# Four PSUM banks in place of two for the first twelve folding steps of the latent query weights

## The chip, the cores and the metric

The kernel runs on all eight cores of one Trainium2 chip. Each core takes four of the 32 sequences (256 tokens), and the cores exchange nothing. The time is that of the device in microseconds, taken on the slowest core.

## The reference

The reference is a decoder of two layers, each with three sublayers, and a layer norm after every residual addition. Of the second layer's cross attention, in which the change lies, this is what matters:

```
q_hk   = (x @ Wq.T).reshape(B, S, H, K)                 # H = 16 heads, K = 128
q_big  = rope(einsum('bshk,hkq->bshq', q_hk, w_kc_q))   # 192 per head
q_r    = einsum('bshq,hqr->bhsr', q_big, W_qr)          # 64 per head
k_r    = einsum('bld,hdr->bhlr', rope(kv_c), W_kr)
attn   = softmax(einsum('bhsr,bhlr->bhsl', q_r, k_r))
ctx    = einsum('bhsd,hkd->bhsk', einsum('bhsl,bld->bhsd', attn, kv_r), w_kc_kv)
out    = ctx (heads side by side) @ Wo.T
```

The sublayer ahead of it is a grouped self attention (32 heads in 8 groups, scores, softmax, values, output projection), and ahead of that stands a mixture of eight experts. Behind it comes a feed-forward sublayer with ternary weights.

## The kernel before, in words

Every engine runs its own instruction stream, written out sublayer by sublayer, and semaphores tie the streams together. Inside a sublayer the work is a software pipeline: `pipelined` (L112) goes through units, and at each unit issues a list of stages, each with its own lag. `soft_pe`, `soft_act`, `soft_dve` and `soft_pool` build these lists for the softmax attentions; the kind `self1` is the grouped self attention, with four units (two pairs of sequences, two parts each).

The latent attention needs products of weights that do not depend on the data: per head `Wq` by `w_kc_q` (kind `q`, 16 steps, one a head), `w_kc_kv` by `Wo` (kind `o`, 8 steps) and `W_qr` by `W_kr` (kind `s`, 8 steps). This is the folding: 32 steps, numbered 0 to 31, laid between the stages of the grouped self attention. `FOLD_TURNS` (L1634) says how many go into each of the seven turns and at which of two places: steps 0 to 3 in the first unit, 4 to 9 in the second, 10 to 13 in the third, 14 to 17 in the fourth, and so on. In TensorE's list the first place stands behind `turn`, the second at the end.

A step of kind `q` has three parts, in three engines:

- `fold_pe` (L1651): TensorE waits for the bank and multiplies into it. The program has two matmuls a step; each is two instructions in the trace, so L1663 shows four of 128x192.
- `fold_act` (L1689): ScalarE copies the product from PSUM into `mid_r`, rounded to the fp32r type (L1699), the high part.
- `fold_dve` (L1701): VectorE subtracts that copy from the product, still in PSUM, and writes the low part (L1713). Only then is the bank free. It adds one to `fold.dve`.

Steps alternate between banks 4 and 5 (`FOLD_BANKS`, L1633), and step n waits for `fold.dve` to reach n - 1 (L1660). Steps of kind `q` read two pieces of the latent weights that are loaded during the mixture of experts; the other two pieces are requested at its end (L2111, L2112).

Around the folding, in TensorE's order: `project` for pair 0 (L769), steps 0 to 9, `scores` of unit 0 (an opening matmul at L810, then L819), `project` for pair 1 and `project_values` (L788), steps 10 to 13, `scores` of unit 1, `turn` of unit 0 (transposes of the exponentials into banks 2 and 3, L841), steps 14 and 15, `values` of unit 0 (L880), steps 16 and 17 (kind `o`, L1675). On ScalarE: copies of queries and keys (L987, L990), copies of steps 0 to 9, of queries and keys again, of steps 10 and 11, the exponential of unit 0 (L1015, with a load of its table ahead of it), copies of steps 12 and 13. On VectorE: steps 0 to 9, maxima and subtraction of unit 0 (L1088, L1095), steps 10 and 11, values' bias (L1182), steps 12 and 13. GpSimd spreads the keys of a pair behind the copy of its keys (L1271). `scores` needs them; `turn` needs the exponential. Matmuls of `keep_warm` (L736, L739) compute nothing that is used. The score banks of this sublayer are 0 and 1; its projections use banks 6 and 7.

Of the kernel before, what the change touches and what calls it, by code (L numbers as in the profile page):

```python
# [37 lines left out]
def named(**fields):  # L38

    return namedtuple("Named", fields)(**fields)  # L40
# [80 lines left out]
def wait_done(eng, sem, unit, times=1):  # L121

    eng.wait_ge(sem.sem, sem.base + (unit + 1) * times)


def wait_freed(eng, sem, unit, back, times=1):

    if isinstance(unit, int) and unit < back:
        return
    eng.wait_ge(sem.sem, sem.base + (unit + 1 - back) * times)  # L130
# [6 lines left out]
def decoder(nc, dram, out):  # L137

    with ExitStack() as ctx:
# [3 lines left out]
        def signals_of(prefix, names):  # L143
            return {n: Signal(ctx.enter_context(nc.semaphore(f"{prefix}_{n}"))) for n in names.split()}
# [29 lines left out]
        ps = ctx.enter_context(nc.psum_tensor("ps", [P, 8, 512], F32))  # L174
# [480 lines left out]
        def at(L, i, k):  # L655

            return 2 * L.upp * i + k, k % 2, 2 * i + k // L.upp, k // L.upp, k % L.upp
# [78 lines left out]
        def keep_warm(bank, n):  # L736

            for _ in range(n):
                nc.tensor.matmul(ps[:, bank, :], ident_bf[:, :], causal[:, :], start=True, stop=True)  # L739

        def soft_pe(L):

            s, pe = L.s, nc.tensor
# [85 lines left out]
            def turn(i, k):  # L829

                u, us, p, slot, a = at(L, i, k)
                if not L.kind == "self1":
                    wait_freed(pe, s.ptc0, u, 1)
                    keep_warm(2, {"cross": (6, 2), "self0": (2, 2), "latent": (8, 0)}[L.kind][u])
                else:
                    wait_freed(pe, s.avT, u, 2)
                wait_done(pe, s.normed if L.kind == "latent" else s.exped, u)
                for half, copied, full in ((0, s.ptc0, s.pt0), (1, s.ptc1, s.pt1)):
                    wait_freed(pe, copied, u, 1)
                    for n in range(4):  # L840
                        mm = pe.transpose(ps[:, 2 + half, n * P:(n + 1) * P], sd[:, us, (4 * half + n) * P:(4 * half + n + 1) * P],  # L841
                                          T.ident)
                    mm.then_inc(full.sem, 1)
# [95 lines left out]
            if L.kind == "latent":  # L939
                run(pe, L, [(turn, g.turn), (scores, g.scores), (project_out, g.out), (latent_values, g.turn)])  # L940
                return
            stages = [(scores, g.scores)] + ([(project, g.project)] if L.kind == "self1" else []) + ([(project_values, g.values_in)] if L.kind != "cross" else [])
            stages += [(turn, g.turn)] + (fold_stage(fold_pe, 0) if L.kind == "self1" else []) + [(turn_heads, g.out)]
            stages += [(values, g.turn), (project_out, g.out)]
            stages += [(turn_x, g.turn_x)] + (fold_stage(fold_pe, 1) if L.kind == "self1" else [(project, g.project)])
            run(pe, L, stages)

# [129 lines left out]
        def soft_dve(L):  # L1077
# [139 lines left out]
            if not L.norm:  # L1217
                stages += [(post(lambda p, slot: dve_scale_rms(L, p, slot)), g.out + 2),
                           (post(lambda p, slot: dve_mean_square(L, p, slot)), g.out + 1)]
            stages += [(top, g.scores), (below_top, g.scores)]  # L1220
            stages += ([(copy_pt, g.turn)] if L.kind in ("cross", "self0") else []) + (fold_stage(fold_dve, 0) if L.kind == "self1" else [])
            stages += [(post(add), g.out), (inverse_sum, g.scores)] if L.kind == "latent" else [(divide_heads, g.turn), (post(add), g.out)]
            if L.kind == "cross":
# [5 lines left out]
            if L.kind == "self1":  # L1229
                stages += [(spread_v, g.values_in), (post(lambda p, slot: dve_low_x(L, p, slot)), g.turn_x)] + fold_stage(fold_dve, 1)  # L1230
# [386 lines left out]
        def norm_act():  # L1617

            for n in range(PAIRS // 2):
# [4 lines left out]
        fold = named(**signals_of("fold", "psum act dve kv"), low=Signal(lin.s.low.sem, PAIRS),  # L1624
                     x_high=Signal(lin.s.kb.sem, PAIRS), x_low=Signal(lin.s.vb.sem, PAIRS))
# [4 lines left out]
        fold_s_full = big[:, 4096:8192].rearrange("p (g x n c) -> p g x n c", g=4, x=2, n=4)  # L1630
        TILE_PAIRS = [(0, 0), (1, 0), (1, 1), (2, 1)]
        steps = [("q", h) for h in range(H1)] + [("o", n) for n in range(8)] + [("s", n) for n in range(8)]
        FOLD_BANKS = (4, 5)  # L1633
        FOLD_TURNS = [(2, 2), (3, 3), (2, 2), (2, 2), (2, 2), (2, 2), (3, 3)]  # L1634

        def fold_stage(do, place):
# [14 lines left out]
        def fold_pe(n):  # L1651

            pe = nc.tensor
            kind, at0 = steps[n]
            bank = ps[:, FOLD_BANKS[n % 2], :]
            if at0 == 0:
                for load in {"q": (ld.latent_q, ld.latent_kq), "o": (ld.latent_o,), "s": (ld.latent_s,)}[kind]:
                    pe.wait_ge(load.sem, 16)
            if n >= 2:
                pe.wait_ge(fold.dve.sem, n - 1)  # L1660
            if kind == "q":
                for kc in range(KC):
                    mm = pe.matmul(bank[:, kc * QC:(kc + 1) * QC], lw.wq[:, at0 * D + kc * P:at0 * D + (kc + 1) * P],  # L1663
                                   lw.wkcq[:, at0 * QC:(at0 + 1) * QC], start=True, stop=True)
            elif kind == "s":
                g, x = at0 // 2, at0 % 2
                for m, (t, pair) in enumerate(TILE_PAIRS):
                    row = x * H1 * QH + (3 * g + t) * P
                    mm = pe.matmul(bank[:, m * P:(m + 1) * P], lw.wqr[0:KV, row:row + P],  # L1669
                                   lw.wkr[0:KV, (4 * g + 2 * pair) * KV:(4 * g + 2 * pair + 2) * KV], start=True, stop=True)  # L1670
            else:
                c, hp = at0 // 4, at0 % 4
                for x in range(2):
                    h = 2 * (2 * hp + x) + c
                    mm = pe.matmul(bank[64 * x:64 * x + 64, 0:D], lw.wkckv[:, h * KV:(h + 1) * KV], lw.wo[:, h * D:(h + 1) * D],  # L1675
                                   start=True, stop=True)
            mm.then_inc(fold.psum.sem, 1)

        def fold_places(n):

            kind, at0 = steps[n]
            bank = ps[:, FOLD_BANKS[n % 2], :]
            if kind == "q":
                parts = [mid_r[:, a * 6144:(a + 1) * 6144].rearrange("p (k x n) -> p k x n", k=KC, x=2)[:, :, :, at0 * QH:(at0 + 1) * QH]
                         for a in range(2)]
                return parts, bank[:, 0:KC * QC].rearrange("p (k x n) -> p k x n", k=KC, x=2)
            return [o_parts[:, a, at0] for a in range(2)], bank[:, 0:D]

        def fold_act(n):  # L1689

            act = nc.scalar
            kind, at0 = steps[n]
            if kind == "s":
                act.wait_ge(fold.dve.sem, n + 1)
                act.activation(fold_s[0][:, at0 // 2, at0 % 2], fold_s_full[:, at0 // 2, at0 % 2], ACT.Copy).then_inc(fold.act.sem, 1)
            else:
                parts, full = fold_places(n)
                act.wait_ge(fold.psum.sem, n + 1)
                act.activation(parts[0], full, ACT.Copy).then_inc(fold.act.sem, 1)  # L1699

        def fold_dve(n):  # L1701

            dve = nc.vector
            kind, at0 = steps[n]
            if kind == "s":
                dve.wait_ge(fold.psum.sem, n + 1)
                dve.tensor_tensor(fold_s_full[:, at0 // 2, at0 % 2].rearrange("p n (x c) -> p (n x) c", x=2),
                                  ps[:, FOLD_BANKS[n % 2], :].rearrange("p (m c) -> p m c", m=8),
                                  T.mask_fold[:, :, None].broadcast_to([P, 8, KV]), ALU.mult).then_inc(fold.dve.sem, 1)
            else:  # L1710
                parts, full = fold_places(n)
                dve.wait_ge(fold.act.sem, n + 1)
                dve.tensor_tensor(parts[1], full, parts[0].bitcast(F32), ALU.subtract).then_inc(fold.dve.sem, 1)  # L1713
# [569 lines left out]
```

## Time and profile before

| | us |
|---|---|
| median of 3 runs | 300.6 |
| lowest and highest run | 299.33, 301.82 |
| the profiled execution | 298.44 |
| its span, slowest core (core 4) | 296.7 |
| its spans, all cores | 293.0 to 296.7 |
| TensorE busy in the span (matmuls) | 250.3 |
| VectorE, ScalarE, GpSimd busy | 191.8, 131.3, 105.5 |

The profiled execution is one run among others, here shorter than the median. Its span goes from the first to the last instruction of a core; its own time has 1.7 us more around it. All rows below are of core 4 unless they name another core, and their times count from the start of that core's span.

### The profile page before, as it was taken

How to read it: one execution, taken by the hardware profiler on the slowest of the kernel's cores; microseconds unless marked ns; L12 is line 12 of the kernel's file. 1: busy time of each engine (PE TensorE's matmuls, PEld its weight loads, DVE VectorE, ACT ScalarE, POOL GpSimd, SP SyncE). 2: the span in 40 equal slices, each digit the busy share in tenths (PEclk: the TensorE clock that was granted, in tenths of full speed). 3: DMA queues.
4: the chain of work that ended last, by engine and by line, in shares of the span. 5: the costliest groups of instructions: out<-in, count | busy, mean ns of one | idle time of the engine just before them, and what ended most of it. 6: DMA issues, size and time to landing. Idle time of an engine off the chain costs nothing.

```text
span 296.7 us, 5144 instructions; the slowest of 8 cores (293.0 to 296.7 us)
## 1 busy us (share of the span) xinstructions
PE 250.3 (84%) x2027; PEld 200.7 (68%) x2027; DVE 191.8 (65%) x385; ACT 131.3 (44%) x273; POOL 105.5 (36%) x96
## 2 busy tenths in 40 slices
PE   0467777889889999889989879899999999879982
PEld 0334335566579998888987657668759998657652
DVE  0076772578448997789885256986529876685753
ACT  0151034367656557845640447574423333144330
POOL 2061100059525856336630503004927764001100
PEclk9979997999999999999999999999999999999999
DMA  7999910002620051454960970000000000000001
GB/s 162 304 335 315 303 41 0 2 0 81 244 105 0 2 186 55 188 212 150 329 234 22 329 288 1 2 0 2 0 2 0 2 0 3 2 0 1 2 0 35
DMA packets 4008, 29.21 MB, mean 98 GB/s; under 512 B 656, under 2 KB 1424, under 8 KB 2192
## 3 DMA queue, kind: packets, MB, share of 16 engines
q1 hardware_dynamic: 3984, 28.89, 29.0%
q8 instruction: 16, 0.26, 0.4%
q14 instruction: 8, 0.07, 0.1%
HBM read 28.62 MB, written 0.26 MB: 97 GB/s over the span
## 4 chain that ended last, share of the span: by engine, by line
PE 34%; DVE 23%; issue 8%; ACT 6%; POOL 1%; POOLq 0%; DVEq 0%; ACTq 0%
PE ps L1438 9%; DVE big_r L1515 4%; DVE work L1824 3%; PE ps L739 3%; PE ps L1455 3%; PE ps L921 3%; PE ps L1669 2%; PE ps L1771 2%; PE ps L1663 2%; PE ps L1792 2%; DVE work L1512 2%; PE ps L1675 1%; DVE mid_r L1558 1%; DVE mid_r L1713 1%; DVE work L1095 1%
## 5 line engine op out<-in xcount | busy, mean ns | idle before, releaser
L1438 PE MATMUL ps<-big_r,mid_r 128*128 128x256 f32 x384 | 48.9, 286 | 4.7 <-DVE mid_r L1558 3.6
L1438 PEld LDWEIGHTS ps<-big_r,mid_r 128*128 128x128 f32 x384 | 46.6, 192 | 6.9 <-DVE mid_r L1558 4.6
L1558 POOL TENSOR_TENSOR mid_r<-big,mid_r 128x1024 fp32r<-128x1024 f32 x17 | 41.3, 2450 | 6.7 <-ACT mid_r L1553 6.7
L238 POOL TENSOR_TENSOR stat<-stat,tables 128x2 f32<-128x2 f32 (+1 forms) x10 | 6.8, 676 | 97.7 <-DVE stat L231 63.8
L739 PE MATMUL ps<-causal,ident_bf 128*128 128x512 bf16 x145 | 36.7, 387 | 0.7 <-DVE X L1541 0.6
L1515 DVE TENSOR_TENSOR big_r<-work,big_r 128x256 fp32r<-128x256 f32 x32 | 35.1, 1099 | 0.9
L1553 ACT ACTIVATE mid_r<-big 128x1024 fp32r<-128x1024 f32 x24 | 25.0, 1052 | 0.3 <-DMA big<-in_experts 0.2
L1455 PE MATMUL ps<-mid_r,big_r 128*128 128x256 f32 x192 | 24.2, 283 | 0.0
L1455 PEld LDWEIGHTS ps<-mid_r,big_r 128*128 128x128 f32 x192 | 23.6, 192 | 0.0
L739 PEld LDWEIGHTS ps<-causal,ident_bf 128*128 128x128 bf16 x145 | 14.0, 100 | 14.0 <-issue 0.9
L1840 POOL TENSOR_TENSOR work<-work 128x512 f32<-128x512 f32 x12 | 19.3, 1607 | 8.0 <-DVE work L1824 7.7
L1512 DVE TENSOR_TENSOR work<-work,ps 128x256 f32<-128x256 f32 x32 | 13.4, 418 | 12.8 <-ACT work L1488 9.2
L1493 ACT ACTIVATE big_r<-work 128x256 fp32r<-128x256 f32 x32 | 13.3, 415 | 17.3 <-DVE work L1512 17.3
L1824 DVE TENSOR_TENSOR work<-ps,tables 128x512 f32<-128x512 f32 x24 | 15.5, 686 | 5.3 <-PE ps L1771 4.4
L1488 ACT ACTIVATE work<-ps 128x256 f32<-128x256 f32 x32 | 12.1, 378 | 10.4 <-PE ps L1438 10.0
L1771 PE MATMUL ps<-x_high,mid_r 128*128 128x256 f32 x96 | 15.8, 282 | 0.2 <-DVE XT_r L323 0.2
L1088 DVE TENSOR_REDUCE scores_max<-ps 128x16 f32<-128x1024 f32 x10 | 12.2, 1222 | 5.8 <-PE ps L1748 3.2
L841 PE MATMUL ps<-tables,work 128*128 128x128 f32 x80 | 11.5, 290 | 5.1 <-ACT work L1015 3.3
L841 PEld LDWEIGHTS ps<-tables,work 128*128 128x128 f32 x80 | 9.5, 148 | 8.8 <-ACT work L1015 4.6
L1713 DVE TENSOR_TENSOR mid_r<-ps,mid_r 128x384 fp32r<-128x384 f32 x16 | 8.6, 555 | 10.6 <-ACT mid_r L1699 10.1
L1663 PE MATMUL ps<-big 128*128 128x192 f32 x64 | 12.3, 336 | 2.8 <-DVE mid_r L1713 2.8
L1015 ACT ACTIVATE work<-work 128x1024 f32<-128x1024 f32 x10 | 10.5, 1054 | 9.1 <-DVE work L1095 9.1
(234 smaller groups left out, 472.8 us busy)
## 6 DMA issues: line engine op xcount, KB each, us to landing
big<-in_experts SPq DMA_DIRECT2D x8, 1536.0 KB, 8.4
big<-in_latent SPq DMA_DIRECT2D x2, 2048.0 KB, 16.0
big<-in_latent SPq DMA_DIRECT2D x1, 2560.0 KB, 10.8
big<-in_ffn SPq DMA_DIRECT2D x1, 2048.0 KB, 20.2
big<-in_early SPq DMA_DIRECT2D x1, 1544.0 KB, 17.3
big<-in_latent SPq DMA_DIRECT2D x1, 1536.0 KB, 8.9
small<-in_small SPq DMA_DIRECT2D x1, 964.5 KB, 12.0
big<-in_early SPq DMA_DIRECT2D x1, 768.0 KB, 7.3
```

The costliest lines, as they stand in the source:

```text
L739: nc.tensor.matmul(ps[:, bank, :], ident_bf[:, :], causal[:, :], start=True, stop=True)
L841: mm = pe.transpose(ps[:, 2 + half, n * P:(n + 1) * P], sd[:, us, (4 * half + n) * P:(4 * half + n + 1) * P], T.ident)
L1438: mm = pe.matmul(ps[:, 2 * n + m % 2, 0:GT], w[:, kc * I + m * P:kc * I + (m + 1) * P], x_parts[:, b, kc, c * GT:(c + 1) * GT], start=y + ...
L1455: mm = pe.matmul(ps[:, 4 + t, 0:D], hidden[:, us, a, m, t * P:(t + 1) * P], expert[slot][b].down[:, m * D:(m + 1) * D], start=m + y == 0, ...
L1512: dve.tensor_tensor(h_full[:, m % 2], silu[:, m % 2], ps[:, 2 + m % 2, 0:GT], ALU.mult).then_inc(moe.h.sem, 1)
L1515: dve.tensor_tensor(hidden[:, us, 1, m - 1], h_full[:, (m - 1) % 2], hidden[:, us, 0, m - 1].bitcast(F32), ALU.subtract).then_inc(moe.h_lo ...
L1553: nc.scalar.activation(piece_of(w_parts[e % 2][:, 0], n), piece_of(raw[e % 2], n), ACT.Copy).then_inc(moe.w_high.sem, 1)
L1558: eng.tensor_tensor(piece_of(w_parts[e % 2][:, 1], n), piece_of(raw[e % 2], n), piece_of(w_parts[e % 2][:, 0], n).bitcast(F32), ALU.subtra ...
L1663: mm = pe.matmul(bank[:, kc * QC:(kc + 1) * QC], lw.wq[:, at0 * D + kc * P:at0 * D + (kc + 1) * P], lw.wkcq[:, at0 * QC:(at0 + 1) * QC], s ...
L1771: mm = pe.matmul(ps[:, 2 * t + x, 0:GT], fold_q[:, a, kc, at0:at0 + P], (x_high, XT_r)[b][:, kc, bass.ds(i * GT, GT)], start=y + kc == 0, ...
L1824: ins = dve.tensor_tensor(turned[:, t, 2 * n:2 * n + 2].rearrange("p x (b s) -> p x b s", s=S), halves_in, table, ALU.mult)
L1840: pool.tensor_tensor(turned[:, b, 0::2], turned[:, b, 0::2], turned[:, b, 1::2], ALU.add).then_inc(qry.add.sem, 1)
```

## The change

The ring of banks gets two more entries, 2 and 3. Steps 0 to 11 go round all four, and step n of them waits until `fold.dve` is n - 3. Steps 12 and 13 wait by the same formula and use banks 4 and 5; from step 14 on, the wait is the old one. Banks 2 and 3 are those of the attention's transposes, so a wait for `fold.dve` to reach 12 is put ahead of the first `turn`. The order of the instructions on every engine stays as it is.

```
--- before.py
+++ after.py
@@ -834,6 +834,8 @@
                     keep_warm(2, {"cross": (6, 2), "self0": (2, 2), "latent": (8, 0)}[L.kind][u])
                 else:
                     wait_freed(pe, s.avT, u, 2)
+                    if u == 0:
+                        pe.wait_ge(fold.dve.sem, FOLD_WIDE)
                 wait_done(pe, s.normed if L.kind == "latent" else s.exped, u)
                 for half, copied, full in ((0, s.ptc0, s.pt0), (1, s.ptc1, s.pt1)):
                     wait_freed(pe, copied, u, 1)
@@ -1630,7 +1632,12 @@
         fold_s_full = big[:, 4096:8192].rearrange("p (g x n c) -> p g x n c", g=4, x=2, n=4)
         TILE_PAIRS = [(0, 0), (1, 0), (1, 1), (2, 1)]
         steps = [("q", h) for h in range(H1)] + [("o", n) for n in range(8)] + [("s", n) for n in range(8)]
-        FOLD_BANKS = (4, 5)
+        FOLD_BANKS = (4, 5, 2, 3)
+        FOLD_WIDE = 12
+
+        def fold_bank(n):
+
+            return ps[:, FOLD_BANKS[n % 4 if n < FOLD_WIDE else n % 2], :]
         FOLD_TURNS = [(2, 2), (3, 3), (2, 2), (2, 2), (2, 2), (2, 2), (3, 3)]
 
         def fold_stage(do, place):
@@ -1652,12 +1659,12 @@
 
             pe = nc.tensor
             kind, at0 = steps[n]
-            bank = ps[:, FOLD_BANKS[n % 2], :]
+            bank = fold_bank(n)
             if at0 == 0:
                 for load in {"q": (ld.latent_q, ld.latent_kq), "o": (ld.latent_o,), "s": (ld.latent_s,)}[kind]:
                     pe.wait_ge(load.sem, 16)
-            if n >= 2:
-                pe.wait_ge(fold.dve.sem, n - 1)
+            if n >= 4:
+                pe.wait_ge(fold.dve.sem, n - 3 if n < FOLD_WIDE + 2 else n - 1)
             if kind == "q":
                 for kc in range(KC):
                     mm = pe.matmul(bank[:, kc * QC:(kc + 1) * QC], lw.wq[:, at0 * D + kc * P:at0 * D + (kc + 1) * P],
@@ -1679,7 +1686,7 @@
         def fold_places(n):
 
             kind, at0 = steps[n]
-            bank = ps[:, FOLD_BANKS[n % 2], :]
+            bank = fold_bank(n)
             if kind == "q":
                 parts = [mid_r[:, a * 6144:(a + 1) * 6144].rearrange("p (k x n) -> p k x n", k=KC, x=2)[:, :, :, at0 * QH:(at0 + 1) * QH]
                          for a in range(2)]
@@ -1705,7 +1712,7 @@
             if kind == "s":
                 dve.wait_ge(fold.psum.sem, n + 1)
                 dve.tensor_tensor(fold_s_full[:, at0 // 2, at0 % 2].rearrange("p n (x c) -> p (n x) c", x=2),
-                                  ps[:, FOLD_BANKS[n % 2], :].rearrange("p (m c) -> p m c", m=8),
+                                  fold_bank(n).rearrange("p (m c) -> p m c", m=8),
                                   T.mask_fold[:, :, None].broadcast_to([P, 8, KV]), ALU.mult).then_inc(fold.dve.sem, 1)
             else:
                 parts, full = fold_places(n)
```

## Rows read from the trace of the kernel before

**Rows 1.** Spans and mean granted TensorE clock of two of the cores.

```profile
core 2: 293.0 us, clock 0.992
...
core 4: 296.7 us, clock 0.987
```

**Rows 2.** Chain that ended last, from 150 us: start us, us, what.

```profile
169.16 0.93 PE ps L1663 x4
...
170.11 0.50 ACT mid_r L1699
...
170.63 0.57 DVE mid_r L1713
```

**Rows 3.** Waits between 166.8 and 176.7 us: total, times, longest.

```profile
PEld ps L1663 <- DVE mid_r L1713: 3.5, 4, 1.0
```

**Rows 4.** Timeline of the first ten steps: start us, us, engine, line.

```profile
166.98 1.47 PE L1663 MATMUL ps<-big 128*128 128x192 f32 x8
...
168.54 1.02 DVE L1713 TENSOR_TENSOR mid_r<-ps,mid_r 128x384 fp32r<-128x384 f32 x2 [4.25 <-ACT mid_r L1699]
...
169.16 1.57 PE L1663 MATMUL ps<-big 128*128 128x192 f32 x8 [0.71 <-DVE mid_r L1713]
...
170.63 1.21 DVE L1713 TENSOR_TENSOR mid_r<-ps,mid_r 128x384 fp32r<-128x384 f32 x2 [1.07 <-ACT mid_r L1699]
170.76 0.49 ACT L1699 ACTIVATE mid_r<-ps 128x384 fp32r<-128x384 f32 x1 [0.16 <-PE ps L1663]
...
175.43 1.27 PEld L1663 LDWEIGHTS ps<-big 128*128 128x128 f32 x8 [0.82 <-DVE mid_r L1713]
...
176.67 0.10 PEld L810 LDWEIGHTS ps<-ident_bf 128*128 128x128 bf16 x1
176.83 0.17 PE L810 MATMUL ps<-ident_bf 128*128 128x2 bf16 x1
```

**Rows 5.** Step instructions of `q` kind by line: durations min/median/max ns, starts.

```profile
L1663 PE MATMUL ps<-big x64: 325/327/431, 167.0 to 186.5; 128*128 128x192 f32 x64
...
L1699 ACT ACTIVATE mid_r<-ps x16: 473/490/497, 167.9 to 186.8; 128x384 fp32r<-128x384 f32 x16
...
L1713 DVE TENSOR_TENSOR mid_r<-ps,mid_r x16: 547/558/558, 168.5 to 188.4; 128x384 fp32r<-128x384 f32 x16
```

**Rows 6.** Timeline around and behind the first twelve steps.

```profile
168.14 1.90 POOL L1271 TENSOR_TENSOR work<-work,tables 128x1024 f32<-128x1024 f32 x1 [1.20 <-ACT work L990]
...
181.21 1.21 DVE L1713 TENSOR_TENSOR mid_r<-ps,mid_r 128x384 fp32r<-128x384 f32 x2 [0.64 <-ACT mid_r L1699]
181.34 0.49 ACT L1699 ACTIVATE mid_r<-ps 128x384 fp32r<-128x384 f32 x1 [0.16 <-PE ps L1663]
...
181.82 1.57 PE L1663 MATMUL ps<-big 128*128 128x192 f32 x8 [0.52 <-DVE mid_r L1713]
181.84 1.28 ACT L1015 ACT_TABLE_LOAD   x1
...
184.34 0.86 PEld L841 LDWEIGHTS ps<-tables,work 128*128 128x128 f32 x8 [0.81 <-ACT work L1015]
...
188.63 1.08 PE L1675 MATMUL ps<-big 128*64 128x256 f32 x8 [0.80 <-DVE mid_r L1713]
```

**Rows 7.** Windows, TensorE alone: length, busy (x), granted clock, DMA share, GB/s.

```profile
48.00:50.00 2.00, 2.00 (x8) 0.51 0.00 0
...
165.00:177.00 12.00, 9.63 (x60) 1.00 0.96 339
177.00:185.00 8.00, 7.48 (x55) 1.00 0.01 3
```

**Rows 8.** Line L1663 on core 2.

```profile
L1663 PE MATMUL ps<-big x64: 326/326/430, 163.5 to 183.0; 128*128 128x192 f32 x64
```

**Rows 9.** TensorE timeline, 48 to 56 us.

```profile
48.12 1.91 PE L739 MATMUL ps<-causal,ident_bf 128*128 128x512 bf16 x4
...
52.56 1.03 PE L739 MATMUL ps<-causal,ident_bf 128*128 128x512 bf16 x4
```

More of the change, by code:

```diff
@@ L836, in turn @@
                     wait_freed(pe, s.avT, u, 2)
+                    if u == 0:
+                        pe.wait_ge(fold.dve.sem, FOLD_WIDE)
                 wait_done(pe, s.normed if L.kind == "latent" else s.exped, u)
@@ L1632, in decoder, with fold_bank @@
         steps = [("q", h) for h in range(H1)] + [("o", n) for n in range(8)] + [("s", n) for n in range(8)]
-        FOLD_BANKS = (4, 5)
+        FOLD_BANKS = (4, 5, 2, 3)
+        FOLD_WIDE = 12
+        def fold_bank(n):
+            return ps[:, FOLD_BANKS[n % 4 if n < FOLD_WIDE else n % 2], :]
         FOLD_TURNS = [(2, 2), (3, 3), (2, 2), (2, 2), (2, 2), (2, 2), (3, 3)]
@@ L1654, in fold_pe @@
             kind, at0 = steps[n]
-            bank = ps[:, FOLD_BANKS[n % 2], :]
+            bank = fold_bank(n)
             if at0 == 0:
@@ L1658, in fold_pe @@
                     pe.wait_ge(load.sem, 16)
-            if n >= 2:
-                pe.wait_ge(fold.dve.sem, n - 1)
+            if n >= 4:
+                pe.wait_ge(fold.dve.sem, n - 3 if n < FOLD_WIDE + 2 else n - 1)
             if kind == "q":
@@ L1681, in fold_places @@
             kind, at0 = steps[n]
-            bank = ps[:, FOLD_BANKS[n % 2], :]
+            bank = fold_bank(n)
             if kind == "q":
@@ L1707, in fold_dve @@
                 dve.tensor_tensor(fold_s_full[:, at0 // 2, at0 % 2].rearrange("p n (x c) -> p (n x) c", x=2),
-                                  ps[:, FOLD_BANKS[n % 2], :].rearrange("p (m c) -> p m c", m=8),
+                                  fold_bank(n).rearrange("p (m c) -> p m c", m=8),
                                   T.mask_fold[:, :, None].broadcast_to([P, 8, KV]), ALU.mult).then_inc(fold.dve.sem, 1)
```

## The prediction

> **What bounds the kernel now.** I read the spans of the cores first, then the chain that ended last, the waits of the stretch where that chain alternates between engines, its timeline, and the granted clock in windows. The metric is the slowest core, and the cores do not end together: core 2 takes 293.0 us and core 4, which the page shows, 296.7 us [rows 1]. That profiled execution took 298.44 us, 2.2 us under the median of 300.6 us.
>
> In the stretch of the change, the chain that ended last goes round three engines: TensorE 0.93 us for a step's four matmuls (L1663), ScalarE 0.50 us for its copy (L1699), VectorE 0.57 us for its subtraction (L1713), and back to TensorE [rows 2]. With the hand-overs (some 0.09 us together) a round is 2.09 us. No engine is full there: the loop is a latency, closed because step n may not write its bank before step n-2 is subtracted. The waits say the same: four times TensorE's weight loads waited for L1713, 3.5 us in all [rows 3]. In the timeline the matmuls of steps 0 and 1 start at 166.98 and of 2 and 3 at 169.16 us; three rounds of 2.09 us later, at 175.43 us, come the weight loads of steps 8 and 9, and the first matmul of the attention scores (L810) starts at 176.83 us [rows 4].
>
> **The change, part by part.** *More banks for steps 0 to 11.* Step n now waits for n-3 finished subtractions, those of steps 0 to n-4, and that is the last user of its bank: the change does relax the wait. What TensorE itself needs: eight matmuls take 1.47 us from the first start to the last end, the last one lasting 0.326 us [rows 4, 5], so seven intervals are 1.144 us, one is 0.163 us, a step 0.654 us and a pair 1.307 us. The other two engines must keep up. ScalarE's copy has a median of 0.490 us and VectorE's subtraction 0.558 us [rows 5], both under 0.654 us. They overlap each other already: ScalarE copies the second step of a pair at 170.76 us while VectorE is in its 1.21 us of that pair [rows 4].
>
> Does the wait for n-4 still bite? First where ScalarE is late, because it copies attention queries and keys before it: VectorE starts steps 0 and 1 at 168.54 us and needs 1.02 us for both, so step 0 is subtracted by 168.54 + 1.02 - 0.46 = 169.10 us (0.46 = 1.02 - 0.558, the start of the second behind the first). Step 4 would begin at 166.98 + 4 x 0.654 = 169.60 us. The margin is half a microsecond. Later, a step's way to freedom is 0.93 + 0.50 + 0.57 + 0.09 = 2.09 us, and four steps of TensorE are 2.61 us: the same margin. So TensorE runs at its own pace, and L810 starts at 166.98 + 5 x 1.307 = 173.52 instead of 176.83 us: **3.31 us earlier**. In parts: 0.87 us in the first round (2.18 - 1.307) and 0.78 us in three further ones, with rounding.
>
> From both sides: three engines working on four banks at once isn't a state that the trace shows for long. Steps 8 and 9, with a start from rest, take 1.40 us until L810's matmul; at that pace throughout, L810 would start at 173.98 us and the gain be 2.85 us. If the weight loads set the pace (1.24 us per pair, from 175.43 us to L810's own load at 176.67 us [rows 4]), it would be 166.98 + 6.20 = 173.18 us and 3.65 us. I take 3.31 us, as the row nearest to it is the unbroken stream of the same eight matmuls.
>
> *What must be ready 3.3 us earlier.* The scores need GpSimd's key spread (L1271), which ends at 168.14 + 1.90 = 170.04 us [rows 6], 3.5 us ahead of the new time. The steps behind step 15 read weights whose load has landed by 177 us: the DMA share falls from 0.96 to 0.01 there [rows 7], and the first matmul on them is at 188.63 us [rows 6], in future about 185.3 us.
>
> *Steps 10 to 15.* Steps 10 and 11 ran unstalled; steps 12 and 13 lost a gap of 0.52 us at 181.82 us [rows 6], which the wider ring removes. I cost this at nothing, since it lies beside ScalarE: behind its copy of step 11 (181.34 + 0.49 us) come a table load of 1.28 us and the exponential, and the transposes (L841) waited 0.81 us for that exponential before 184.34 us [rows 6]. TensorE arrives there another half microsecond early and waits longer. What carries the gain through is step 11's copy, which moves by 3.3 us with its matmuls, and with it table load, exponential and transposes. VectorE's steps 12 and 13 come behind ScalarE's copies and move alike. Steps 14 and on have their old rule.
>
> *The added wait.* Before the first transpose into banks 2 and 3, TensorE waits for step 11's subtraction. That ended at 181.21 + 1.21 = 182.42 us, while the transpose could only go at 184.34 us [rows 6]: 1.9 us to spare, and both ends move together. Queued behind it are the transposes, steps 14 and 15 and the values; its price is 0, and were VectorE late by more than 1.9 us, everything would be late by the excess.
>
> *Does the gain reach the end?* A natural experiment answers this. On core 2 the same first matmul starts at 163.5 us rather than 167.0 us [rows 5, 8], 3.5 us earlier, and the core ends 3.7 us earlier [rows 1]. What lies behind the start takes 129.5 us on one and 129.7 us on the other, so nothing there hangs on a fixed time. All loads are in by then. The sum is -3.31 us: 298.44 becomes 295.1 us for the profiled execution, and the median 300.6 becomes **297.3 us** (-1.1%).
>
> A rule speaks against this. The Trainium skill (Trainium Kernel Development and Optimization, Best Practices) says "Mind PSUM pressure: TensorE tiling speeds up compute but not PSUM evacuation". If emptying the banks were the limit, more banks would give nothing; it is the first rival below. The trace speaks against it with the two durations under 0.654 us.
>
> **The rivals.** *1. Emptying sets the pace.* If ScalarE and VectorE couldn't both read PSUM at full speed while TensorE writes it, a step would cost their sum, 0.49 + 0.56 = 1.05 us, which is today's 2.09 us per pair; the gain would be nil and the time 300.6 us. For it: the old ring never let all three engines run without a pause. Against it: their durations spread by only 24 and 11 ns [rows 5], although some of them overlap and some don't. An intermediate case, with a step at 0.85 us, leaves 10 x (0.85 - 0.654) = 2.0 us less: 299.3 us.
>
> *2. The gain is taken back at the exponential.* If table load or exponential were tied to something else, TensorE would wait for it and the time stay at 300.6 us. For it: TensorE already waited 0.81 us there. Against it: the table load starts 0.01 us behind step 11's copy, so it's that copy that held it.
>
> *3. Slower: the clock of TensorE.* If the stretch ran at the lower of its two levels (1.2 instead of 2.4 GHz), the ten steps would take 13.1 instead of 6.5 us. That the lower level doubles the time is seen elsewhere: four matmuls of L739 take 1.91 us with a granted clock of 0.51, and 1.03 us at full clock [rows 7, 9]. The net would be 6.54 - 3.31 = +3.2 us: **303.8 us**, slower by 1.1%. It turns to a loss once more than five of the ten steps run at the lower level. For it: the stretch has short waits and sits behind a change of stage. Against it: the granted clock is 1.00 from 165 to 177 us although TensorE idles for 2.4 of those 12 us [rows 7], and the change takes idle time away.
>
> The Trainium skill (TensorE: Matmul & The Clock Gate, A second HAM failure mode: psum-queue depth-cycling) describes a kernel that cycles through PSUM banks and idles so often between its groups that its clock swings between the levels. By that rule the clock would suffer with the idling before, which the trace's 1.00 does not bear out.
>
> **How the numbers follow.** The forecast has 0.82, rival 1 with its intermediate case 0.08, rival 2 0.07, rival 3 0.03. The forecast's own range is 2.85 to 3.65 us of gain, 296.95 to 297.75 us, and runs of this kernel spread from 299.33 to 301.82 us, 1.2 us to either side. That gives 295.8 us below (296.95 - 1.2, rounded). Above it gives 298.95 us, and I go to 299.5 us to take in the intermediate case; the cases without a gain and the slower one, 0.15 or so together, stay outside. A change of 1%, 3.0 us, is about what a measurement of this kernel can tell from none. The expected gain is barely over it, so of the 0.82 some 0.54 falls beyond 1% and 0.28 within; with the rivals that makes faster 0.55, same 0.42, slower 0.03.
>
> **What would show each step right or wrong.** Right: the ten steps' 40 matmuls in one unbroken group of about 6.7 us; L1663's waits for L1713 between the first matmul and L810 gone; L810 6.5 us behind the first matmul, not 9.85 us; the wait of L841 for the exponential grown from 0.8 to some 1.4 us; the stretch from the first matmul to the end of the core 126.4 instead of 129.7 us. Wrong: copies or subtractions longer than 0.65 us (rival 1); L810 early but the table load not (rival 2); a granted clock under 1.00 or matmuls much longer than 0.327 us in the stretch (rival 3); or an added wait that shows up ahead of the first transpose.

## The result and the profile after

The changed kernel takes 297.61 us (median of five runs, 295.68 to 304.93) against 300.6 us; the ratio is 0.9894, 95% interval 0.9857 to 0.9932. In a later job it is 0.9882 (0.9837 to 0.9927). The profiled execution took 296.09 us, with spans of 290.2 to 294.3 us (before 293.0 to 296.7 us [rows 1]).

The comparisons leave out executions in which cores ran from the folding on at a lower granted clock, 9 of the 19 of the changed kernel over all jobs (303.3 to 310.5 us) and 2 of the 75 of the kernel before, so the gain is shown only where the clock holds: with these executions counted, the medians of the three jobs are 297.6, 307.4 and 296.9 us against 300.6, 298.8 and 300.5 us.

The page of the slowest core, core 0, opens with the span, the busy time and, among the slices, the granted clock:

```profile
span 294.3 us, 5133 instructions; the slowest of 8 cores (290.2 to 294.3 us)
...
PE 249.1 (85%) x2015; PEld 202.1 (69%) x2027; DVE 191.7 (65%) x385; ACT 131.5 (45%) x273; POOL 105.6 (36%) x96
...
PEclk9989997899999999999999999999999999999999
```

The timeline of that core through the folding (start, length, engine, line); these rows answer to [rows 4] and [rows 6]:

```profile
168.16 6.67 PE L1670 MATMUL ps<-big 128*128 128x192 f32 x40
...
169.73 6.21 DVE L1720 TENSOR_TENSOR mid_r<-ps,mid_r 128x384 fp32r<-128x384 f32 x10 [4.25 <-ACT mid_r L1706]
170.32 0.49 ACT L1706 ACTIVATE mid_r<-ps 128x384 fp32r<-128x384 f32 x1 [0.16 <-PE ps L1670]
170.97 0.49 ACT L1706 ACTIVATE mid_r<-ps 128x384 fp32r<-128x384 f32 x1 [0.16 <-PE ps L1670]
...
174.67 0.17 PE L810 MATMUL ps<-ident_bf 128*128 128x2 bf16 x1
...
177.62 2.82 PE L1670 MATMUL ps<-big 128*128 128x192 f32 x16
...
179.17 0.49 ACT L1706 ACTIVATE mid_r<-ps 128x384 fp32r<-128x384 f32 x1 [0.16 <-PE ps L1670]
179.68 1.28 ACT L1017 ACT_TABLE_LOAD   x1
...
180.98 1.06 ACT L1017 ACTIVATE work<-work 128x1024 f32<-128x1024 f32 x1
...
182.15 0.85 PEld L843 LDWEIGHTS ps<-tables,work 128*128 128x128 f32 x8 [1.57 <-issue]
182.18 1.06 PE L843 MATMUL ps<-tables,work 128*128 128x128 f32 x8 [0.72 <-ACT work L1017]
...
186.47 1.08 PE L1682 MATMUL ps<-big 128*64 128x256 f32 x8 [0.80 <-DVE mid_r L1720]
```

The 40 matmuls of steps 0 to 9 are one group of 6.67 us, VectorE's ten subtractions one of 6.21 us, and ScalarE makes a copy every 0.65 us, each time after waiting 0.16 us for TensorE. L810 starts 174.67 - 168.16 = 6.51 us behind the first matmul; before it was 9.85 us [rows 4]. The first matmul of step 16 (L1682) follows at 18.31 us, before at 21.65 us [rows 4, 6]: 3.34 us less. The answer for the line of the matmuls (L1670, before L1663) has nothing any more under what its engine waited for, where it had 7.1 us on VectorE:

```profile
L1670 PE MATMUL ps<-big x64: 326/326/409, 168.2 to 184.3; 128*128 128x192 f32 x64
its engine sat idle before it (us, times) until:
who waited for it (us, times):
  ACT mid_r L1706: 1.8, 11
```

From the first of these matmuls to the end of the core it is 126.1 to 126.5 us on the eight cores (294.3 - 168.2 = 126.1 here), where it was 129.4 to 129.7 us [rows 1, 4, 8]. This stretch, from the first folding matmul to the end of the core, is the finest ruler of this study: what a core loses ahead of the folding drops out of it.

### The profile page after: what moved, and what is told of

Read it like the earlier page. It is cut to its first block, busy times and chain, and to the rows that moved or that the text cites. A ratio compares the mean times of both kernels' runs of the same rounds, so it can differ in the third digit from the quotient of the medians.

```text
span 294.3 us, 5133 instructions; the slowest of 8 cores (290.2 to 294.3 us)
## 1 busy us (share of the span) xinstructions
PE 249.1 (85%) x2015; PEld 202.1 (69%) x2027; DVE 191.7 (65%) x385; ACT 131.5 (45%) x273; POOL 105.6 (36%) x96
## 4 chain that ended last, share of the span: by engine, by line
PE 35%; DVE 22%; issue 7%; ACT 5%; POOL 1%; POOLq 0%; DVEq 0%; ACTq 0%
PE ps L1440 9%; DVE big_r L1517 5%; DVE work L1831 3%; PE ps L739 3%; PE ps L1457 3%; PE ps L923 3%; PE ps L1670 3%; PE ps L1676 2%; PE ps L1778 2%; PE ps L1799 2%; DVE work L1514 2%; PE ps L1682 1%; DVE mid_r L1560 1%; DVE work L1097 1%; DVE scores_max L1090 1%
## 5 line engine op out<-in xcount | busy, mean ns | idle before, releaser
L739 PE MATMUL ps<-causal,ident_bf 128*128 128x512 bf16 x134 | 34.6, 389 | 2.0 <-issue 0.8
L392 PE MATMUL ps<-XT,big 128*128 128x128 f32 x16 | 4.0, 429 | 11.9 <-DMA tables<-in_tables 11.9
L1778 PEld LDWEIGHTS ps<-x_high,mid_r 128*128 128x128 f32 x96 | 13.3, 189 | 0.7 <-issue 0.7
```

The lines of the kernel that those rows point to most:

```text
L1778: mm = pe.matmul(ps[:, 2 * t + x, 0:GT], fold_q[:, a, kc, at0:at0 + P], (x_high, XT_r)[b][:, kc, bass.ds(i * GT, GT)], start=y + kc == 0, ...
```

## The experiments

All times of the table count from the first folding matmul and are read in each kernel's profile as above; the stretch is that to the end of the core, over all eight cores where no other number is given. e6 and e8 have no row: in e6 all eight profiled cores and in e8 six of them ran at the lower clock.

| kernel | L810 | exponential | transposes | stretch |
|---|---|---|---|---|
| before | 9.85 | 16.16 | 17.36 | 129.4 to 129.7 |
| changed | 6.51 | 12.82 | 14.02 | 126.1 to 126.5 |
| e1, four banks for steps 0 to 3 | 8.08 | 14.39 | 15.60 | 127.7 to 127.9 |
| e2, three banks | 7.11 | 13.42 | 14.62 | 126.8 |
| e3, copy made twice | 7.06 | 13.86 | 15.06 | 127.2 to 127.3 |
| e4, stricter wait (two cores) | 6.50 | 12.81 | 15.35 | 128.0 to 128.1 |
| e5, two banks and the wait | 9.86 | 16.17 | 17.37 | 129.5 to 129.6 |
| e7, two banks, early table | 9.86 | 14.75 | 17.37 | 128.5 |
| e9, late loads | 6.50 | 12.81 | 14.01 | 126.1 to 126.2; one core 128.3 |
| e10, late loads, early table | 6.50 | 11.39 | 13.22 | 124.8 to 124.9; four cores 127.9 to 129.5 |
| e11, changed, again | 6.50 | 12.81 | 14.01 | 126.1 to 126.2 |
| e12, changed, early table | 6.50 | 11.39 | 13.22 | 124.7 to 124.8 |

**e1: how many rounds count.**

```
-        FOLD_WIDE = 12
+        FOLD_WIDE = 4
```

> The ring of four banks for steps 0 to 3 only (with the formula, steps 4 and 5 still wait for n-3). Theory (a latency loop of 2.09 us whose rounds the ring size removes one by one): steps 0 to 5 run at TensorE's pace, step 6 waits for step 4's subtraction (2.61 + 2.09 = 4.70 us behind the first matmul), step 8 comes at 6.79, L810 at 8.2 us behind the first matmul of the folding (9.85 before, 6.51 with twelve wide steps), and the stretch from that matmul to the end of the core is 128.0 us (129.7 before, 126.2 after). Rival (the gain comes from the last rounds or from the gap of steps 12 and 13): L810 stays near 9.9 us or the stretch near 129.7 us.

The timeline of TensorE:

```profile
167.41 4.07 PE L1670 MATMUL ps<-big 128*128 128x192 f32 x24
172.00 1.57 PE L1670 MATMUL ps<-big 128*128 128x192 f32 x8 [0.52 <-DVE mid_r L1720]
174.09 1.57 PE L1670 MATMUL ps<-big 128*128 128x192 f32 x8 [0.52 <-DVE mid_r L1720]
175.49 0.17 PE L810 MATMUL ps<-ident_bf 128*128 128x2 bf16 x1
```

Six steps in one go, then the two old waits of 0.52 us, then L810 at 8.08 us. The gain to the end is 1.8 us, a little over half, for two of four rounds. Ratio 0.9945 (0.9909 to 0.9982). Each round gives its own 0.8 to 0.9 us, as the latency loop of the prediction has it.

**e2: three banks.**

```
-            return ps[:, FOLD_BANKS[n % 4 if n < FOLD_WIDE else n % 2], :]
+            return ps[:, FOLD_BANKS[n % 3 if n < FOLD_WIDE else n % 2], :]
...
-            if n >= 4:
-                pe.wait_ge(fold.dve.sem, n - 3 if n < FOLD_WIDE + 2 else n - 1)
+            if n >= 3:
+                pe.wait_ge(fold.dve.sem, n - 2 if n < FOLD_WIDE + 2 else n - 1)
```

> Three banks (4, 5, 2) for the first twelve steps. Theory (max of 2.09 us over the number of banks and TensorE's 0.654 us): a step costs 0.697 us, L810 comes 7.0 us behind the first matmul, the stretch to the end of the core is 126.7 us, so 2.85 of the 3.34 us of gain. Rival (every bank gives an equal share): L810 at 8.2 us, stretch 128.0 us.

```profile
169.30 7.27 PE L1670 MATMUL ps<-big 128*128 128x192 f32 x40
176.41 0.17 PE L810 MATMUL ps<-ident_bf 128*128 128x2 bf16 x1
```

This timeline of TensorE has the 40 matmuls in 7.27 us, so 0.71 us a step, and L810 at 7.11 us. The stretch is 126.8 us: three banks hold 2.7 of the 3.3 us, as a round of 2.09 us over three steps asks. Ratio 0.9929 (0.9889 to 0.9969). The expectation had 7.0 and 126.7 us. The rival, an equal share for each bank (8.2 and 128.0 us), falls.

**e3: emptying made dearer.**

```
                 act.wait_ge(fold.psum.sem, n + 1)
+                if n < 12:
+                    act.activation(parts[1], full, ACT.Copy)
                 act.activation(parts[0], full, ACT.Copy).then_inc(fold.act.sem, 1)
```

> The changed kernel with ScalarE's copy of steps 0 to 11 made twice (the first into the low part's place, which VectorE overwrites): extra work, same result. Theory (more banks help only while ScalarE and VectorE each need less than 0.654 us a step): ScalarE needs 1.03 us a step, L810 comes at 8.5 us instead of 6.51 us, the table load of the exponential 14.35 instead of 11.52 us behind the first matmul, and the stretch to the end is 129.0 us, nearly that of before. Rival (four banks hide the emptying whatever it costs): 6.5 us and 126.2 us.

The timeline of its slowest core; L1707 is the added copy, L1708 the real one:

```profile
166.41 7.22 PE L1670 MATMUL ps<-big 128*128 128x192 f32 x40
...
171.34 0.56 DVE L1722 TENSOR_TENSOR mid_r<-ps,mid_r 128x384 fp32r<-128x384 f32 x1 [0.20 <-ACT mid_r L1708]
171.46 0.61 ACT L1708 ACTIVATE mid_r<-ps 128x384 fp32r<-128x384 f32 x1
171.83 0.62 ACT L1707 ACTIVATE mid_r<-ps 128x384 fp32r<-128x384 f32 x1
172.10 0.56 DVE L1722 TENSOR_TENSOR mid_r<-ps,mid_r 128x384 fp32r<-128x384 f32 x1 [0.21 <-ACT mid_r L1708]
...
173.47 0.17 PE L810 MATMUL ps<-ident_bf 128*128 128x2 bf16 x1
```

Both expectations miss. ScalarE starts a copy every 0.37 us although each lasts 0.6 us: two copies in a row overlap. So the doubled copy costs 0.76 us a step (the distance of the subtractions) and not 1.03 us. That is still over 0.654 us, and the rest follows: L810 half a microsecond late, the exponential 1.04 us, the end 1.0 us. The theory stands; its size for the doubled copy was wrong. This is one execution, so the reading rests on its eight cores and not on its time. It is here that the Trainium skill's "Mind PSUM pressure: TensorE tiling speeds up compute but not PSUM evacuation" (Trainium Kernel Development and Optimization, Best Practices) begins to bind; in the changed kernel itself ScalarE waits for TensorE.

**e4 and e5: the added wait.** In e4 the wait ahead of the first transposes asks for 14 subtractions instead of 12; in e5 the kernel before gets the wait and nothing else.

```
                     if u == 0:
-                        pe.wait_ge(fold.dve.sem, FOLD_WIDE)
+                        pe.wait_ge(fold.dve.sem, FOLD_WIDE + 2)
```

> The changed kernel with the added wait ahead of the first transposes raised from 12 to 14 subtractions, so from a wait that was long fulfilled to one that decides. Theory: the transposes (L843) start behind the subtraction of step 13, at 15.3 instead of 13.99 us behind the first matmul, 1.35 us late; VectorE's maxima and ScalarE's second exponential don't hang on them, so only about 0.4 us reach the end (stretch 126.6 us). Rival (all that stands behind the wait is on the path): 127.5 us. If the wait of 12 already cost something, the step from 12 to 14 costs less than this.

> The kernel before, with two banks, and only the added wait for twelve subtractions ahead of the first transposes. Theory: it is fulfilled 1.9 us before it is asked, so it costs nothing: transposes 17.36 us behind the first matmul, stretch 129.7 us. Rival (an extra wait costs its own hand-over on the path): 129.8 to 130 us.

e5 costs nothing: transposes at 17.37 us, stretch as before, 297.33 us in its one execution beside a median of 298.8 us. In e4 the transposes come at 15.35 us as expected, but the end is late by 1.9 us, more than either expectation. The timeline of TensorE on core 3, one of the two cores of that execution whose clock was high up to there, and its windows (length, busy, granted clock, DMA share, GB/s):

```profile
178.32 1.09 PE L843 MATMUL ps<-tables,work 128*128 128x128 f32 x8 [2.06 <-DVE mid_r L1720]
179.25 2.70 PE L1670 MATMUL ps<-big 128*128 128x192 f32 x8
...
183.21 1.06 PE L1682 MATMUL ps<-big 128*64 128x256 f32 x8
```

```profile
176.00:178.00 2.00, 0.26 (x4) 1.00 0.01 4
...
180.00:182.00 2.00, 2.00 (x9) 0.50 0.00 0
...
184.00:186.00 2.00, 2.00 (x19) 1.00 0.03 8
```

TensorE stood idle for 2.06 us, and then the clock was granted at 0.50 of full speed, its lower level of 1.2 GHz: steps 14 and 15 take 2.70 us instead of 1.55 us. Step 16 comes 183.21 - 162.97 = 20.24 us behind the first matmul instead of 18.31 us. A wait that is 1.35 us too strict cost 1.9 us; the one of the change costs nothing. In all three executions of e4 most cores ran at the lower clock, so only these two cores are read.

**e6, e12 and e7: what bounds it now.** ScalarE loads the exponential's table early, with two banks (e7) and with four (e6 and e12, the same kernel twice). An exponential of one column, whose result nobody uses, makes it load there.

```
-                stages = [(copy_qkv, g.project)] + stages
+                def load_exp(i, k):
+                    if i == 0 and k == 0:
+                        act.activation(scores_sum[:, 0, 0:1], ones[:, 0:1], ACT.Exp)
+                stages = [(load_exp, g.scores), (copy_qkv, g.project)] + stages
```

> The changed kernel, and ScalarE loads the table of the exponential ahead of its second copies of queries and keys, where it idles 2.07 us, by one exponential of a single column whose result nobody reads. Theory (behind the change the path runs over ScalarE: copy of step 11, table load of 1.28 us, exponential): the exponential starts 11.5 instead of 12.8 us behind the first matmul, the transposes come 0.8 us earlier (then TensorE's second scores hold them), VectorE's maxima of unit 1 some 1.2 us earlier, and the stretch to the end is 125.0 instead of 126.2 us; ratio to before 0.985. Rival (TensorE bounds this stretch now): 126.2 us, 0.989. A second rival: the table is loaded a second time, and nothing is won.

> The kernel before, with two banks, and the same early table load. The exponential (ended 184.20 us) and TensorE (free at 184.34 us) met there, so the transposes can't come earlier, but the copies and subtractions of steps 12 and 13 and the maxima behind them can, by about 1.1 us. Theory (the two edits remove different waits and add up): stretch 128.6 us instead of 129.7 us. Rival (both remove the same wait): more than 2 us here, or nothing in the kernel with both.

> The changed kernel with the early table load of the exponential (the loads of the latent weights in their old place), once more. Theory: where the clock stays at 1.00, the exponential starts 11.4 us behind the first folding matmul, the transposes at 13.2 us instead of 14.0 us, and the stretch to the end is 124.8 us against 126.2 us of the changed kernel and 129.5 us of before; the ratio to before is then near 0.984. Rival: the same cores as in the late-load kernels, which lost 3 to 5 us behind step 15 although their clock stood at 1.00 until then, lose them here too; that would speak against the late load as their cause.

Timelines of e7, of the kernel before, and of e12 follow, each of its slowest core:

```profile
181.14 1.05 ACT L1015 ACTIVATE work<-work 128x1024 f32<-128x1024 f32 x1
...
183.76 0.85 PEld L841 LDWEIGHTS ps<-tables,work 128*128 128x128 f32 x8 [0.81 <-issue]
...
183.90 1.22 DVE L1094 TENSOR_REDUCE scores_max<-ps 128x16 f32<-128x1024 f32 x1
```

```profile
183.32 1.09 PE L819 MATMUL ps<-work 64*64 64x512 f32 x8
184.10 0.85 ACT L1699 ACTIVATE mid_r<-ps 128x384 fp32r<-128x384 f32 x2
184.34 1.09 PE L841 MATMUL ps<-tables,work 128*128 128x128 f32 x8
```

```profile
175.72 1.28 ACT L1080 ACT_TABLE_LOAD   x1
...
179.90 1.05 ACT L1017 ACTIVATE work<-work 128x1024 f32<-128x1024 f32 x1
...
181.73 0.86 PEld L843 LDWEIGHTS ps<-tables,work 128*128 128x128 f32 x8 [0.81 <-issue]
...
182.30 1.22 DVE L1096 TENSOR_REDUCE scores_max<-ps 128x16 f32<-128x1024 f32 x1
...
185.39 1.08 PE L1688 MATMUL ps<-big 128*64 128x256 f32 x8 [0.22 <-DVE mid_r L1726]
```

In e7 the exponential ends at 182.19 us, the transposes' weights are loaded at 183.76 us with a gap of 0.81 us before them that waits for nothing. In the kernel before, the scores' matmuls (L819) run to 184.41 us and the transposes follow without a gap. So there TensorE wasn't waiting for the exponential: both came to the same point, within 0.15 us. With two banks the early table brings 1.0 us, through VectorE's maxima (L1094, 17.5 instead of 18.6 us behind the first matmul). With four it brings 1.4 us (126.2 to 124.75 us): the maxima come 1.4 us earlier (13.8 instead of 15.2 us) and the transposes 0.8 us. Both edits together shorten the stretch by 4.75 us (129.5 to 124.75 us), 0.4 us more than the 3.35 and 1.0 us of each alone. In e7 TensorE's second scores, behind the gap of 0.52 us that two banks leave at step 12, still hold the maxima (they end at 182.74 + 1.09 = 183.83 us, the maxima start at 183.90 us); four banks take that gap away. So the two edits do not remove the same wait, TensorE alone does not bound the stretch of the changed kernel, and a second table load does not eat the gain: these rivals fall. Every execution of e6 (306.3 to 308.0 us) and six of eight of e12 (305.5 to 307.9 us) had cores at the lower clock. The kernel was the faster one only where the clock held: 295.03 and 295.72 us, against a median of 299.02 us for the kernel before in that job.

**e8, e11: the changed kernel again; e9, e10: late loads.** e9 is the changed kernel, e10 the one of e12, with

```
             sp.wait_ge(moe.down.sem, PAIRS * E)
+            sp.wait_ge(fold.psum.sem, 10)
             sp.dma_start(big[:, 7168:12288], dram["latent"][:, 7168:12288]).then_inc(ld.latent_o.sem, 16)
```

> The changed kernel again, beside the next ones on one chip. Theory: the stretch from the first folding matmul to the end of a core is 126.1 to 126.5 us on every core, 3.3 to 3.4 us under before; ratio to before 0.989. Rival (part of the measured 3 us was chance ahead of the folding): ratio nearer to 1.0, with a stretch of more than 127 us.

> The changed kernel once more, beside the two with late loads, on one chip. Theory: cores that keep a granted clock of 1.00 behind the folding show a stretch of 126.2 us; some cores fall to 0.81 from the ten steps on and show about 140 us. Rival (the fall has to do with the chip or the hour and not with the kernel): it is then as frequent in the kernel before and in the two with late loads.

> The changed kernel, with SyncE holding the last two loads of latent weights until step 9 is multiplied, so that no transfer runs beside the ten dense steps. The question is what lowers TensorE's granted clock from 1.00 to 0.81 on some cores from these steps on. Theory (the dense f32 steps together with the 300 to 400 GB/s of loads): the cores keep 1.00, nearly every execution; the first load (10.8 us) lands before step 16 asks for it (18.3 us behind the first matmul), so the stretch to the end stays 126.2 us and the time some 3 us under before. Rival (the density on TensorE alone): cores fall to 0.81 as often as with e11_after, and the stretch of these is near 140 us.

> The late loads and the early table load of the exponential together. Theory: where the clock stays at 1.00, the exponential starts 11.5 us behind the first matmul and the stretch to the end is 125.0 us, 1.2 us under that of the changed kernel; the time is 1.5% under before. Rival for the table load: 126.2 us. Rival for the clock: the cores fall as with the loads in place.

e8 and e11 repeat the stretch on every core whose clock stayed at 1.00: 126.1 to 126.2 us. The expectation of e8 said so for every core, and there it missed: six cores took 139.4 to 141.1 us. Late loads were a mistake. On one core of e9 and four of e10 the load wasn't there when step 16 wanted it; TensorE on core 1 of e9, and its windows:

```profile
185.69 1.73 PE L1682 MATMUL ps<-big 128*64 128x256 f32 x8 [1.40 <-DMA big<-in_latent]
...
187.47 1.98 PE L819 MATMUL ps<-work 64*64 64x512 f32 x8
```

```profile
184.00:186.00 2.00, 0.60 (x15) 1.00 1.10 297
186.00:188.00 2.00, 2.00 (x13) 0.50 0.89 319
```

After 1.40 us of waiting for the transfer, 0.60 us of busy time in two, the clock goes to 0.50, and the core loses 2.1 us. The ratios are 0.9931 (0.9891 to 0.9971) and 0.9948 (0.9912 to 0.9984), beside 0.9882 (0.9837 to 0.9927) for e11; the intervals overlap, so it is the rows and not the ratios that show the loss. The early table load keeps its 1.4 us in the four cores of e10 that did not wait (124.8 to 124.9 us). The time that I gave for the landing, 10.8 us, was that of a load issued at another moment; here step 16 got its weights 12 us after the issue. On the clock, e9 and e10 had two executions each of twelve with cores at the lower value, e11 one of six: nothing follows from that, and the question of e9 stays open.

## Why the prediction was right, and where it wasn't

**A latency loop, not a full engine: shown.** The 40 matmuls run without a pause (e11 too), with three banks the pace is what 2.09 us over three gives (e2), and with four wide steps the gain is that of two rounds (e1).

**L810 3.31 us earlier: measured 3.34 us.** The interval of 0.163 us from an unbroken group held for 40 matmuls: (6.67 - 0.326) / 39 = 0.163 us.

**Everything else ready 3.3 us earlier: shown for the key spread and the loads**, none of which TensorE waited for. The shift reaches the end: 3.3 to 3.4 us on the stretch (129.5 to 126.2 us in most cores). The comparison of core 2 with core 4 had said so.

**Steps 12 and 13 at nothing: the number held, the reading didn't.** I took the 0.81 us ahead of the transposes' weight loads [rows 6] for a wait for the exponential. A gap of 0.81 us stands behind the scores' matmuls (L819) also where nothing is waited for, as in e7. So TensorE did not have 0.81 us to spare there, and the gap of 0.52 us at step 12 was not hidden behind a wait: TensorE and ScalarE met at 184.3 us. That the term of nothing held was in part luck. ScalarE's side moved by 3.35 us and TensorE's by that and more, so the transposes followed ScalarE; had only one of them moved, the other would have held the transposes, as in e7, where they stay at 17.37 us although the exponential starts 1.4 us earlier. After the change the transposes do wait: the gap in the row of weight loads is 1.57 us, where the prediction had some 1.4 us, but TensorE's matmuls are idle for 0.72 us of it. There the next microsecond lies.

**The added wait free: shown** (e5), and e4 gives its price where it decides.

**Rival 1, emptying**: refuted for this kernel; the medians of 0.492 us for a copy and 0.558 us for a subtraction are as before. It becomes true when ScalarE needs 0.76 us a step (e3). **Rival 2, the exponential**: refuted; the table load starts 0.02 us behind step 11's copy (179.17 + 0.49 us, then 179.68 us) and moved with it. **Rival 3, the clock**: in the profiled execution refuted, with 1.00 on every core from the first folding matmul to within 4 us of the end. But I had it at 3 in 100 with the level of 1.2 GHz as its only form, and argued that less idle time speaks against it. What other executions show is another form, described below, in which more work and not less comes before the fall. The Trainium skill (TensorE: Matmul & The Clock Gate, A second HAM failure mode: psum-queue depth-cycling) describes a clock that swings between the two levels in a kernel that cycles through PSUM banks and idles briefly between its groups. This case's traces do not show that swing: the clock is 1.00 through the folding before, with idle times of 0.5 to 0.7 us between the groups, and after, with none. On cores that had 1.00 until then it fell to 0.50 behind longer idleness, 2.06 us in e4 and 1.40 us in e9. By the comparison the forecast of 297.3 us stands; as a description of all executions it left out what weighs most.

## What to carry to other kernels

When a chain goes round three engines and none is full, the time of one round over the number of buffers, and the busiest engine's own time per step, tell before any edit what one more buffer brings and when it stops: here 1.05, 0.70, and 0.654 us. A gap ahead of a weight load isn't a wait until the matmuls' row shows one too. And a kernel from which pauses of TensorE were removed should be run many times, and its granted clock read core by core, before the gain is believed: here 9 of 19 executions lost more to the clock than the change gives, whatever the cause.

## What the hardware showed unexpectedly

In e8 the changed kernel's profile has two cores at 288.6 and 292.3 us and six at 303.9 to 306.7 us. The windows of TensorE on core 0 and, second, on core 4 of that same execution (length, busy, granted clock, DMA share, GB/s):

```profile
168.00:170.00 2.00, 2.00 (x15) 1.00 1.01 340
170.00:172.00 2.00, 2.00 (x16) 0.82 1.00 279
172.00:174.00 2.00, 2.00 (x18) 0.81 0.94 385
...
200.00:220.00 20.00, 20.00 (x124) 0.71 0.00 1
...
240.00:260.00 20.00, 20.00 (x218) 0.81 0.01 1
```

```profile
172.00:174.00 2.00, 2.00 (x16) 1.00 1.02 426
...
240.00:260.00 20.00, 16.23 (x202) 1.00 0.01 2
```

On core 0 the granted clock goes from 1.00 to 0.81 about 6 us into the dense steps (the first matmul is at 164.46 us), with TensorE busy all the time and 280 to 385 GB/s of loads beside it, and stays there until its last 3 us, but for one time; the stretch becomes 139.4 us. Between 200 and 220 us the mean is 0.71, because the clock goes from 0.81 to 0.50 for some 7 us (from 208 to 214 us it is 0.50, with TensorE busy for all 6.00 us). All six cores have such a time, of 7 to 10 us, and cores 4 and 5 have none. So on these cores the level of 0.50 came without idleness, other than in e4 and e9.

The fall to 0.81 comes in pairs. Wherever one of the cores 0 and 1, 2 and 3, 4 and 5, or 6 and 7 had a mean granted clock under 0.95, its neighbour had too: 70 pairs in 36 executions, without an exception, in 16 of them only one pair of the chip. In e8 it comes at 170.1 and 170.3 us on cores 0 and 1 and at 168.3 and 168.5 us on cores 2 and 3, each counted from the start of its own span, although cores 0 and 2 start the folding at the same time (164.46 and 164.45 us). So one core's own work alone doesn't set it.

Executions with such cores: in e8's job 7 of 8 (before: 1 of 17, two-bank e7: 0 of 10), in e12's job 6 of 8 (before: 0 of 11), in e11's job 1 of 6 (before: 1 of 23). Over all runs there were 34 of 82 with three or four banks and 2 of 86 with two. So it goes with the wide ring, but its share differs from job to job, and no run separates the cause: the density of TensorE, what the other engines do beside it, the loads, or the chip. It stays open.

Two copies in a row on ScalarE overlap: their starts are 0.37 us apart, where one lasts 0.49 us when alone and 0.61 us here (e3). The kernel before shows it too: the copies of steps 12 and 13 take 0.85 us together (184.10 us).
